# Where the second half's output-weight loads, the weight splits and the rotary angle work stand in a four-layer kernel

## What was changed

The second half's loads of wo go from pair 4j+5 to pair 4j+7 of that half. All splits of wo, of both halves, go from pair h+8 to pair h+10. The rotary angles are begun in pass 1 where it was pass 2, and each later step (positions, angle reductions, sine and cosine, tables) also comes one pass earlier in the program's order on DVE and ACT.

```diff
 WO_GROUP = 4
+OUT_LAG = PAIRS + 3
 def wo_load_slot(half, j):
-    return TILES * PAIRS * half + (WO_GROUP * j + 5 if half else 0)
+    return TILES * PAIRS * half + (WO_GROUP * j + WO_GROUP + OUT_LAG - PAIRS if half else 0)
 def wo_split_slot(half, h):
-    return TILES * PAIRS * half + h + 8
-OUT_LAG = PAIRS + 3
+    return TILES * PAIRS * half + h + WO_GROUP + OUT_LAG - PAIRS + 3
...
# ACT, in the loop over passes
-                if i == 5:
+                if i == 4:
                     act.wait_ge(setup_v, 15)
                     nc.scalar.activation(sin_t, red, ACT.Sin).then_inc(setup_a, 1)
-                if i == 6:
+                if i == 5:
                     act.wait_ge(setup_v, 22)
                     nc.scalar.activation(cos_t, trig, ACT.Sin).then_inc(setup_a, 1)
...
# DVE, in the loop over passes
+                if i == 1:
+                    positions()
                 if i == 2:
-                    positions()
+                    reduce_angle(red, 0.0)
                 if i == 3:
-                    reduce_angle(red, 0.0)
-                if i == 4:
                     dve.wait_ge(block_done, 1)
                     reduce_angle(trig, 0.25)
-                if i == 7:
+                if i == 6:
                     rope_tables()
                 if blk + 1 < len(BLOCK_ORDER) and 3 <= tile < 3 + KT:
                     split_w(blk + 1, tile - 3)
```

## The program it belongs to

```python
q = jnp.einsum('bsd,ed->bse', x, Wq).reshape(bsz, seqlen, HQ, D)   # HQ = 32, D = 128
k = ...                                                             # HK = 8 heads
v = ...
q = _rope(_rmsnorm(q, q_norm_w), pos)       # pos = cache_seqlens + arange
k = _rope(_rmsnorm(k, k_norm_w), pos)
# keys and values: 512 from the pages of the cache, 32 of the sequence itself
scores = jnp.einsum('bqhd,bkhd->bhqk', q, k_all) * SCALE
probs = jax.nn.softmax(jnp.where(valid, scores, -1e30), axis=-1)
o = jnp.einsum('bhqk,bkhd->bqhd', probs, v_all)
x = x + jnp.einsum('bse,de->bsd', o.reshape(bsz, seqlen, HQ * D), Wo)
# three more layers follow: a gated MLP and two linear layers, all with adapters
```

## Where the time went without the edit

| what | before |
|---|---|
| median of three runs | 1495.32 us (1494.94 to 1495.77) |
| profiled execution: its own time, and its span | 1496.76 us, span 1494.9 us |
| busy share of the span | PE 99%, DVE 61%, ACT 47%, POOL 36% |
| chain that ended last | PE 91%, DVE 4%, ACT 1%, DMA 1% |
| 8 loads of wo (1024 KB each), issue to landing | median 7.6 us |
| DMA in the 20 us from 770 us | 0.83 busy, 249 GB/s |
| DMA in the 40 us from 300 us | 0.98 busy, 331 GB/s |

### Its profile

One profiled execution on the slowest core, in us unless ns is written; L12 is line 12 of the kernel. 1 busy time (PEld: TensorE's weight loads), 2 busy tenths in 40 slices (PEclk: granted clock), 3 DMA queues, 4 the chain that ended last, 5 costly groups with the idle time before them and its releaser, 6 DMA issues.

```text
span 1494.9 us, 27083 instructions
## 1 busy us (share of the span) xinstructions
PE 1474.0 (99%) x8062; PEld 1237.1 (83%) x8062; DVE 908.6 (61%) x2211; ACT 701.8 (47%) x1556; POOL 539.7 (36%) x567
## 2 busy tenths in 40 slices
PE   9999999999999999999989999999999999999998
PEld 6788888787888888888878888888888888888886
DVE  6898989948666666666566666666663321113753
ACT  5677777746544444444445444444443211113420
POOL 0677776644444444443333444444440000000000
PEclk9999999999999999999999999999999999999999
DMA  7344344598766666667877888887653543330001
GB/s 266 95 116 135 110 141 129 152 324 249 210 198 198 196 195 194 196 197 197 234 224 212 219 217 217 214 213 211 193 166 99 168 129 92 88 107 1 0 0 57
DMA packets 269706, 245.19 MB, mean 164 GB/s; under 512 B 38082, under 2 KB 237010, under 8 KB 266130
## 3 DMA queue, kind: packets, MB, share of 16 engines
q1 hardware_dynamic: 236946, 145.81, 34.5%
q0 software_dynamic: 30912, 88.45, 20.7%
q10 hardware_dynamic: 1728, 9.44, 1.7%
HBM read 210.59 MB, written 27.26 MB: 159 GB/s over the span
## 4 chain that ended last, share of the span: by engine, by line
PE 91%; DVE 4%; issue 2%; ACT 1%; DMA 1%; POOL 0%; ACTq 0%; DVEq 0%; POOLq 0%
PE o_ps L755 15%; PE sc L726 8%; PE pt_ps L735 7%; PE sc L725 7%; PE mm L693 4%; PE mm L697 4%; PE mm L694 4%; PE out_ps L774 4%; PE out_ps L773 4%; PE out_ps L772 4%; PE o_ps L761 4%; PE bank L843 3%; PE bank L847 3%; PE bank L839 3%; PE bank L853 3%; PE tn L709 2%
## 5 line engine op out<-in xcount | busy, mean ns | idle before, releaser
L1041 ACT ACTIVATE probs<-probs,rows 128x544 f32<-128x544 f32 x256 | 191.9, 750 | 248.9 <-DVE rows L1281 243.8
L755 PEld LDWEIGHTS o_ps<-pT,vc 128*128 128x128 f32 x2048 | 267.4, 192 | 39.1 <-ACT pT L1048 18.4
L755 PE MATMUL o_ps<-pT,vc 128*128 128x128 f32 x2048 | 273.5, 277 | 9.9 <-ACT pT L1048 9.4
L1673 POOL DMA_INDIRECT vc<-in_vcache,vrow x256 | 252.8, 987 | 78.2 <-issue 78.2
L1281 DVE CUSTOM_DVE_ANT_0 probs<-sc,mask 128x544 f32<-128x544 f32 x256 | 185.2, 723 | 140.0 <-PE sc L726 138.0
L1048 ACT COPY pT<-pt_ps 128x512 f32<-128x512 f32 x256 | 149.5, 584 | 148.4 <-PE pt_ps L735 147.9
L1671 POOL DMA_DIRECT2D vown<-v_d x64 | 48.0, 750 | 392.3 <-PE o_ps L761 392.3
L726 PE MATMUL sc<-kc,q 128*128 128x288 f32 x512 | 166.4, 407 | 0.0
L693 PE MATMUL mm<-w_hi,xt_lo 128*128 128x512 f32 x384 | 158.6, 413 | 1.5 <-ACT w_hi L999 1.3
L1651 POOL TENSOR_TENSOR rstd<-var,halfs 128x4 f32<-128x4 f32 x80 | 116.9, 1462 | 107.2 <-DVE var L1241 107.2
L735 PE MATMUL pt_ps<-ident,probs 128*128 128x128 f32 x1024 | 155.0, 274 | 0.0
(11 more groups left out here) (176 smaller groups left out, 2479.7 us busy)
## 6 DMA issues: line engine op xcount, KB each, us to landing
kc<-in_kcache SPq DMA_DIRECT2D x1024, 64.0 KB
q_d<-stage SPq DMA_DIRECT2D x64, 256.0 KB, 2.4
q<-q_d POOLq DMA_DIRECT2D x64, 256.0 KB, 4.5
w_raw<-in_wqkv SPq DMA_DIRECT2D x11, 1024.0 KB, 5.8
wo_raw<-in_wo ACTq DMA_DIRECT2D x8, 1024.0 KB, 7.6
w_f<-in_w_gu SPq DMA_DIRECT2D x11, 512.0 KB, 3.9
b_gu<-in_b_gu SPq DMA_DIRECT2D x32, 172.0 KB, 5.2
a_gu_raw<-b_gu SPq DMA_DIRECT2D x10, 512.0 KB, 5.2
```

The source lines that it names most:

```text
L755: last = nc.tensor.matmul(o_ps[:, u % 2, g * P:(g + 1) * P], vc[u % 2][:, c, D * g:D * g + D], pT[:, n % 2, c * P:(c + 1) * P], start=(g = ...
L1041: nc.scalar.activation(probs[:, n % 2, 0:KEYS], probs[:, n % 2, 0:KEYS], ACT.Exp, bias=minv[:, n % 2:n % 2 + 1], scale=-1.0, accum_out=psu ...
L1673: nc.gpsimd.indirect_dma_start(out=vc[u % 2][:, i, :], out_offset=None, in_=t["vcache"], in_offset=bass.IndirectOffsetOnAxis(ap=vrow[:, u, ...
```

## Measured

Run time went down by 0.92%.

| what | before | after |
|---|---|---|
| median | 1495.45 us (1494.94 to 1495.77) | 1480.21 us (1479.79 to 1482.29) |
| profiled execution: its own time, and its span | 1496.76 us, 1494.9 us | 1479.79 us, 1478.0 us |
| ratio of the times | | 0.9908 (95% interval 0.9894 to 0.9921) |

The forecast was 1481 us, within 1478.5 to 1486. The change makes the kernel 15.2 us faster at the median; by the interval it is 12 to 16.

What follows compares the result with a forecast made beforehand. PE was taken to bound the kernel nearly everywhere. From 1495.3 us, 14.9 for the waits and 0.5 at the start came off, giving 1480; 1 added for denser DMA traffic made 1481 us, range 1478.5 to 1486.

Steps and rivals of the forecast that it cites:

- The main cause: Second half's reloads of wo: ACT waits for PE's freeing head, so PE stands still four times, 8.7 us in all.
- The size: Second half's reloads: three waits with slow clock cost 12.7 us, the first about 2.2; all 14.9 us should come back.
- Nothing is left to wait for: Second half's loads, two pairs later: ACT reaches them after copying probabilities PE turned behind the freeing head; 14.9 us back.
- The rival, reloads that land late: Second half: four splits wait 4 us each, slow clock behind, and 2 more at the start: 1497 us; slower: 0.02.
- denser DMA traffic: Reloads squeezed into 12.7 us units beside the cache's pages: 1 us added to the forecast.
- The start: Rotary tables a pass earlier: little gain, as pass 8 on PE then waits for a split; -0.5 us, within 2 either way.
- The first half's splits: Splits of wo in the first half: they wait for nothing at either place, so no change.

## Looking back

### Why the prediction was right: the wait stood in ACT's order of work, and PE paid for it

**The main cause.** ACT issued each of four reloads of output weights at a place in its order where PE had not yet run the output head that frees the memory; ACT was idle 4.3 us for it, and behind that stood the exponentials and the copy of probabilities that PE needed next. Moving loads and splits by two pairs and leaving the rotary steps alone took 1479.86 us against 1493.76 (ratio 0.9905); the whole change had 0.9908. Moving only the splits left the four waits of PE, 8.1 us, and took 1491.96.

**The size.** The prediction counted 14.9 us: three units of four pairs that lasted 16.95 us where an undisturbed one lasts 12.73, and 2.2 for a first wait with no slow clock behind it, which measured 2.0. The traces of before and after agree: from 737 us on the four disturbed stretches lasted 14.78, 16.96, 16.96 and about 16.95 us, and each lasts 12.74 after, 14.7 us in all. The median moved 15.2 us from the kernel before to the kernel after, and 13.9 for the loads and splits alone. That the count came so near is in part luck, since it was taken from one execution: a wait with no slow clock behind it cost 2.0 us, or 2.6 where ACT also copied a weight split behind the load, and one with it 4.2; in the three profiled executions with these waits, the slow clock followed three, two and one of the four. By these prices the same four waits with no slow clock at all would cost 9.8 us (2.0 and three times 2.6), an estimate.

**"Nothing is left to wait for" after two pairs** held: ACT's order shows no idle time ahead of a load. One pair would have done: with the loads moved by only one (and the splits by two), ACT was still idle 1.4 us at each, PE waited not at all, and the kernel took 1479.38 us. At that place PE is still busy with two score products and the freeing head, and the exponentials behind the load need those scores anyway: with the loads two pairs later ACT was idle 1.21 us for them at the first load, and 1.41 with the loads one pair later.

**The rival, reloads that land late**, did not come about. The prediction gave a load some 9 us before its split; it got 10.3, the four loads landed 7.2 to 7.9 us after their issue, and the DMA moved 280 to 305 GB/s there with PE busy throughout. The 1 us that the prediction added for denser DMA traffic did not appear either: units lasted 12.74 us, against 12.73 for an undisturbed one before.

**The start**, with the rotary tables begun a pass earlier, was forecast at -0.5 us, within 2 either way. The rotary steps alone took 1494.57 us against 1493.76, ratio 1.0004 (0.9995 to 1.0013): no measurable effect. The reason given held in the trace: with the tables ahead of the last split of the next weights, PE's pass 8 waited 2.1 us for that split, in place of 2.5 us for the first turned pass. The two traces of before and after alone had suggested 1.6 us of gain by the first value product of a sequence's own tokens (327.9 against 326.3 us); that was scatter, since the same instruction started at 326.2 with only the splits moved and the rotary steps as before, and at 327.9 with only the rotary steps moved.

**The first half's splits** were taken to change nothing. Outside the middle PE waited 0.7 us for its turned probabilities before (9.4 less 8.7) and 0.7 after.

### What to carry to other kernels

A DMA that an engine issues for itself is a place in that engine's order of work: if its wait is for a later step of another engine, everything behind it waits too, and the other engine may need just that. Place it behind the instruction that already proves the wait over, or at least where the other engine has more work in front of it than the wait lasts. Weigh such a wait by the period of the loop with and without it, not by the idle time shown, since the matmuls after it may run slower as well.

### What the runs showed of the hardware

The same wait of PE was sometimes followed by a slow clock and sometimes not. In the kernel before, PE's first wait of 1.8 us was not, and those of 2.3 us behind it were; busy time by stretch (columns as above, the clock third from the end):

```profile
737.00:743.00 6.00, 4.22 (x28) 3.50 (x27) 3.15 (x10) 2.62 (x6) 0.00 (x0) 1.00 1.02 305
754.00:759.00 5.00, 4.31 (x18) 4.02 (x19) 3.67 (x11) 3.10 (x8) 0.00 (x0) 0.66 0.97 332
771.00:776.00 5.00, 4.38 (x19) 4.05 (x20) 3.67 (x12) 3.03 (x8) 0.00 (x0) 0.66 0.95 319
```

With only the splits moved, the third wait was 2.3 us as well, and the clock stayed up:

```profile
765.00:770.00 5.00, 2.78 (x19) 2.58 (x20) 3.59 (x11) 4.11 (x9) 0.00 (x0) 1.00 0.91 306
```

In the three traces that have these waits, the slow clock followed none of the four waits of 1.8 us and six of the eight of 2.3 us. Whether the length decides, no run here shows.

At the slow level four transposes took 0.85 us, as these rows of the chain of waits of the kernel before show; at full clock they take 0.44.

```profile
744.43 0.44 PE pt_ps L735 x4
...
756.60 0.85 PE pt_ps L735 x4
```

A mean of 0.66 over 5 us is thus a mixture of 1.2 and 2.4 GHz. The Trainium skill (TensorE: Matmul & The Clock Gate, Part 1: The HAM clock gate) says that the array's clock has only these two levels and follows how busy the array has lately been; on the two levels the trace agrees, with 0.85 us against 0.44. The clock fits part of the scatter: 21 executions of the kernel before, beside the experiments, lay between 1490.93 and 1495.40 us, and the eight longest had a mean clock of 0.995, the five shortest 0.998. It is not all of it, since the profiled execution took 1496.76 us at 0.997. What decides whether a given wait is followed by the slow clock stays open.

DVE's split of the projection weights (`w_lo`) took 0.68 or 1.26 us with the same operands, and the part of the rotation that POOL starts beside it took 1.30 or 0.73. Two such pairs of the kernel before, in order of time:

```profile
49.34 1.30 POOL L1659 TENSOR_TENSOR rs<-tq,tab 128x256 f32<-128x256 f32 x1
49.36 0.68 DVE L1230 TENSOR_TENSOR w_lo<-w_raw,w_hi 128x512 fp32r<-128x512 f32 x1
...
285.38 0.73 POOL L1659 TENSOR_TENSOR rs<-tq,tab 128x256 f32<-128x256 f32 x1
285.40 1.26 DVE L1230 TENSOR_TENSOR w_lo<-w_raw,w_hi 128x512 fp32r<-128x512 f32 x1
```

The two start within 0.03 us of each other, and one of them always takes its long time, never both and never neither: so it was in all 240 such pairs of the six traces (between 44 and 304 us, 40 in each). The Trainium skill (SBUF — State Buffer, SBUF: two separate sides) says that a DVE instruction with two inputs in SBUF and a POOL instruction that reads SBUF share a pair of ports, and that the one that starts first has it for its whole instruction while the other is blocked. The trace agrees that one of the two loses, but the loser took 0.57 to 0.58 us longer, less than the 0.68 or 0.73 us that the winner ran, and POOL's start was recorded no later than DVE's whichever of them lost. How often DVE lost differed between executions (21, 15, 7 and 3 times of 40 in four kernels with the same rotary steps, a mean of 0.99, 0.90, 0.78 and 0.73 us for that split), and no gain or loss of the whole kernel was shown for it.
